# One square, sum, root and reciprocal per chunk of 1024 columns, instead of one per half of 512, in a recommendation tower

### Which function is being tuned?

```python
def layer_norm(x, g, b):
    m = jnp.mean(x, axis=-1, keepdims=True)
    v = jnp.mean(jnp.square(x - m), axis=-1, keepdims=True)
    return (x - m) * jax.lax.rsqrt(v + EPS) * g + b
e = jnp.stack([tbl_0[ids[:, 0]], ..., tbl_25[ids[:, 25]]], axis=1)      # 2048 x 26 x 64
x = layer_norm(dense_t @ Wd.T, gd, bd)                                  # 2048 x 128
y = layer_norm(jnp.einsum('bnd,ed->bne', e, Ws), gs, bs)                # 2048 x 26 x 128
y = jnp.einsum('bne,pn->bep', y, Wsi)                                   # 2048 x 128 x 32
y = layer_norm(y, gsi, bsi)                                             # over the 32
T = jnp.concatenate([x[:, None, :], jnp.swapaxes(y, 1, 2)], axis=1)     # 2048 x 33 x 128
Z = jnp.einsum('bnd,bmd->bnm', T, T)
out = layer_norm(Z[:, TRIL_I, TRIL_J] @ Wl.T, gl, bl)                   # masked to 384 columns
h = jnp.concatenate([out, dense_t], axis=1)
h = jnp.maximum(h @ W_top1 + b_top1, 0.0)
h = jnp.maximum(h @ W_top2 + b_top2, 0.0)
y = h @ W_top3
```

### What was edited?

Squares, sums, root and reciprocal of a chunk are each one instruction over both halves; the semaphores count once per chunk. The products into `T` stay two, one per half, and both follow the one reciprocal.

```diff
--- before.py
+++ after.py
@@ -913,12 +913,13 @@
                     if early:
                         z_copy(c, 0)
                     if exists(t):
-                        for h in range(2):
-                            act.wait_ge(y_full, 2 * n + h + 1)
-
-                            if later(2 * n + h - 1):
-                                act.wait_ge(ssq_ready, 2 * n + h - 1)
-                            nc.scalar.activation(sq[:, h, :], pY[:, h, :], ACT.Square).then_inc(sq_ready, 1)
+                        act.wait_ge(y_full, 2 * n + 2)
+
+                        if later(n):
+                            act.wait_ge(ssq_ready, n)
+                        nc.scalar.activation(sq[:, :, :].rearrange("e h b -> e (h b)"),
+                                             pY[:, :, :].rearrange("e h b -> e (h b)"), ACT.Square)\
+                            .then_inc(sq_ready, 1)
                     if c == 3 and u == 0 and exists(t - 4):
                         act.wait_ge(top_full, i - 1)
                         copy(y_sb[:, bass.ds(TB * (t - 4), 2 * TB)], pW[0:1, 0:256]).then_inc(y_ready, 1)
@@ -934,13 +935,13 @@
                         copy(cz[:, 256:384].rearrange("b (s r c) -> b s r c", r=8, c=8), rects(v, 8))\
                             .then_inc(cz_act, 1)
                     if exists(t):
-                        for h in range(2):
-                            act.wait_ge(ssq_ready, 2 * n + h + 1)
-
-                            if later(2 * n + h - 1):
-                                act.wait_ge(rstd2_ready, 2 * n + h - 1)
-                            nc.scalar.activation(sd2[:, h, :], ssq[:, h, :], ACT.Sqrt, bias=eps[:, 1:2])\
-                                .then_inc(sd2_ready, 1)
+                        act.wait_ge(ssq_ready, n + 1)
+
+                        if later(n):
+                            act.wait_ge(rstd2_ready, n)
+                        nc.scalar.activation(sd2[:, :, :].rearrange("e h b -> e (h b)"),
+                                             ssq[:, :, :].rearrange("e h b -> e (h b)"), ACT.Sqrt, bias=eps[:, 1:2])\
+                            .then_inc(sd2_ready, 1)
                     if c == 0 and is_tile(t, 0):
                         mixed(0, 1, 1)
                         for q in range(4):
@@ -1218,20 +1219,22 @@
                     V.tensor_scalar(z_sb[:, :], pW[:, 0:DIMS], mv[:, 0:1], rstd3[:, 0:1], ALU.subtract, ALU.mult)\
                         .then_inc(z_ready, 1)
 
-                def sum_squares(n, h):
+                def sum_squares(n):
                     if not exists(t):
                         return
-                    dve.wait_ge(sq_ready, 2 * n + h + 1)
-                    V.tensor_reduce(ssq[:, h, :], sq[:, h, :].rearrange("e (b p) -> e b p", p=P), X, ALU.add)\
+                    dve.wait_ge(sq_ready, n + 1)
+                    V.tensor_reduce(ssq[:, :, :].rearrange("e h b -> e (h b)"),
+                                    sq[:, :, :].rearrange("e h (b p) -> e (h b) p", p=P), X, ALU.add)\
                         .then_inc(ssq_ready, 1)
 
                 def normalize(c, n, h):
 
                     if not exists(t):
                         return
-                    dve.wait_ge(sd2_ready, 2 * n + h + 1)
-                    V.reciprocal(rstd2[:, h, :], sd2[:, h, :]).then_inc(rstd2_ready, 1)
-                    dve.wait_ge(rstd2_ready, 2 * n + h + 1)
+                    if h == 0:
+                        dve.wait_ge(sd2_ready, n + 1)
+                        V.reciprocal(rstd2[:, :, :], sd2[:, :, :]).then_inc(rstd2_ready, 1)
+                        dve.wait_ge(rstd2_ready, n + 1)
 
                     if later(8 * t + 2 * c + h - 7):
                         dve.wait_ge(z_full, 8 * t + 2 * c + h - 7)
@@ -1277,8 +1280,7 @@
                         ln1_scale(1)
                     if c == 3:
                         pairs_rest()
-                    sum_squares(n, 0)
-                    sum_squares(n, 1)
+                    sum_squares(n)
                     normalize(c, n, 0)
                     if c == 0 and is_tile(t, 0):
 
```

### Where does the old version spend its time?

The page is one execution under the profiler, slowest core; times in us unless marked ns, Lnnn a source line. Parts: engine busy times, 40 slices in busy tenths (PEclk is TensorE's granted clock), DMA queues, the critical chain, the costliest instruction groups (busy, mean ns, idle before and its releaser), DMA issues.

```text
span 636.3 us, 16798 instructions
## 1 busy us (share of the span) xinstructions
PE 536.2 (84%) x6611; PEld 429.8 (68%) x6611; DVE 456.0 (72%) x967; ACT 330.4 (52%) x838; POOL 401.1 (63%) x425
## 2 busy tenths in 40 slices
PE   3765763859799978999999969999999699988887
PEld 3753643648587856877777748786878487866665
DVE  5533492956979793989797939897979498986610
ACT  0601252535666573666665626666666366655522
POOL 6777777777777777777777777777777773000000
PEclk9867775878699997999999979999999899997999
DMA  6716172472666674575657664847485738262210
GB/s 188 218 26 131 28 148 30 79 151 43 154 80 153 82 160 55 129 105 133 100 136 98 150 81 82 152 96 138 105 129 122 109 48 171 56 126 55 36 37 2
DMA packets 146672, 65.58 MB, mean 103 GB/s; under 512 B 131151, under 2 KB 132049, under 8 KB 146593
## 3 DMA queue, kind: packets, MB, share of 16 engines
q1 hardware_dynamic: 133282, 50.85, 37.9%
q0 software_dynamic: 13312, 13.66, 14.6%
HBM read 41.92 MB, written 22.55 MB: 101 GB/s over the span
## 4 chain that ended last, share of the span: by engine, by line
POOL 59%; issue 20%; PE 9%; DVE 6%; DMA 3%; ACT 2%; DVEq 0%; SPq 0%; ACTq 0%
POOL e_sb L401 59%; PE pW L621 2%; DVE ssq L1225 1%; PE pY L577 1%; DMA z_dram<-zs 1%; DVE m_lo L1255 1%; DMA e_sb<-tbl,idx_all 1%; PE pM L557 1%; PE pA L658 1%; ACT m_hi L778 1%; PE pW L658 1%; DVE ege L1123 1%; DVE m_lo L1253 1%; DVE es_sb L1152 1%; PE pA L694 1%
## 5 line engine op out<-in xcount | busy, mean ns | idle before, releaser
L401 POOL DMA_INDIRECT e_sb<-tbl,idx_all x416 | 400.0, 962 | 129.0 <-issue 126.5
L778 ACT ACTIVATE m_hi<-pM 64x512 fp32r<-64x512 f32 x128 | 75.5, 589 | 56.2 <-PE pM L557 54.6
L1253 DVE TENSOR_TENSOR m_lo<-pM,m_hi 64x512 fp32r<-64x512 f32 x64 | 43.2, 675 | 79.5 <-ACT m_hi L778 75.0
L921 ACT ACTIVATE sq<-pY 128x512 f32<-128x512 f32 x128 | 74.9, 598 | 40.7 <-PE pY L577 37.9
L1238 DVE TENSOR_TENSOR T<-pY,rstd 128x512 f32<-128x512 f32 x128 | 88.6, 692 | 4.4
L1225 DVE TENSOR_REDUCE ssq<-sq 128x16 f32<-128x512 f32 x128 | 82.0, 679 | 13.0 <-ACT sq L921 12.2
L557 PE MATMUL pM<-mixw,en_sb 104*128 104x128 f32 x512 | 74.4, 292 | 5.5 <-DMA en_sb<-e_dram 5.5
L557 PEld LDWEIGHTS pM<-mixw,en_sb 104*128 104x128 f32 x512 | 71.0, 207 | 11.0 <-DMA en_sb<-e_dram 6.7
L517 PE MATMUL pA<-ident,e_sb 128*128 128x128 f32 x208 | 37.1, 328 | 41.1 <-DMA e_sb<-tbl,idx_all 41.1
L492 PE MATMUL pZ<-T 128*32 128x34 f32 x4096 | 60.3, 201 | 10.9 <-DVE T L1238 10.9
L492 PEld LDWEIGHTS pZ<-T 128*32 128x32 f32 x4096 | 45.9, 113 | 33.9 <-DVE T L1238 14.0
(11 more groups left out here) (168 smaller groups left out, 795.6 us busy)
## 6 DMA issues: line engine op xcount, KB each, us to landing
e_dram<-es_sb SPq DMA_DIRECT2D x32, 416.0 KB
en_sb<-e_dram SPq DMA_DIRECT2D x32, 416.0 KB
z_dram<-zs SPq DMA_DIRECT2D x32, 272.0 KB
zb<-z_dram SPq DMA_DIRECT2D x16, 544.0 KB, 3.6
e_sb<-tbl,idx_all POOLq DMA_INDIRECT x416, 2.5
dt_all<-dT SPq DMA_DIRECT2D x2, 1024.0 KB, 6.7
wl<-WlT SPq DMA_DIRECT2D x1, 1024.0 KB
w<-W SPq DMA_DIRECT2D x2, 512.0 KB
```

What stands on the lines that cost most here:

```text
L401: pool.indirect_dma_start(out=e_sb[v][:, n * D:(n + 1) * D], out_offset=None, in_=tables[n], in_offset=bass.IndirectOffsetOnAxis(ap=idx_al ...
L778: return nc.scalar.activation(out, in_, ACT.Copy, **k)
L921: nc.scalar.activation(sq[:, h, :], pY[:, h, :], ACT.Square).then_inc(sq_ready, 1)
L1253: V.tensor_tensor(m0_lo[0:D, :], pM[0:D, :], m0_hi[0:D, :], ALU.subtract).then_inc(m_rest, 1)
```

### How long did it take before?

| | before |
|---|---|
| time, median of 3 runs | 640.19 us (639.27 to 641.22) |
| time of the profiled execution | 638.1 us |
| its span | 636.3 us |
| TensorE busy | 536.2 us (84%) |
| VectorE busy | 456.0 us (72%) |
| GpSimd busy | 401.1 us (63%), all before about 532 us |
| ScalarE busy | 330.4 us (52%) |
| mean granted TensorE clock | 0.916 of full speed |

### What happened to the run time?

The edit cost 0.95% of the run time.

The changed kernel took 644.41 us (median of 7 runs, 642.53 to 647.09) against 639.00 us for the kernel before (7 runs, 637.65 to 641.22): 5.4 us slower by the medians. The ratios in this document compare fast runs alone; here it is 1.0095 with a 95% interval of 1.006 to 1.0129, which is 6.1 us, between 3.8 and 8.2. So the loss is clear of noise, under 1% of the time, and its size is known to about 2 us. The profiled execution of the changed kernel took 647.1 us with a span of 645.4 us, its slowest run; the one of before took 638.1 us with a span of 636.3 us. So the spans of the two traces lie 9.1 us apart where the medians lie 5.4 us apart, and their sizes are to be read with that in mind.

A forecast was written before the change was run, and what follows sets the result against it. GpSimd's gather, 32.5 us per tile, was taken to set the pace until about 500 us, hiding the loss. Behind it 3.5 us lost less 1.7 us gained gave +1.8 us: 642.0 us, range 638.3 to 648.0.

The forecast's parts named there:

- one term of the sum: TensorE waiting less for the gather and reaching the last transposes earlier, taken as a gain of 1.7 us.
- the loss per tile: Two or a little more exposed chunks of four were to cost 1.4 us per tile.
- Until about 500 us the gather sets the pace and the slack takes the loss: Up to the last gather, about 531 us, tiles of 31.5 us stay under the gather's 32.5 us.
- 2.5 us of margin at the release of the gather's buffer: VectorE releases the gather buffer some 2.5 us ahead of need; about 1.4 us of that go.
- A loss of 1.4 us per tile, 31.5 us in all: Engines other than the gather, at about 30 us per tile, lose 1.4 us and need 31.5 us.
- The sum's late start: On VectorE the sum starts about 0.5 us later, since the square needs both halves and takes about 1.1 us.
- exposed chunks: Chunks paying the added latency, 0.6 us each; 0.1 us where VectorE is behind or TensorE has a backlog.
- The saved reciprocal: On VectorE one reciprocal per chunk goes, about 0.27 us to its successor.
- the place that was meant: TensorE's eight transposes behind its 4.71 us wait for the gather, 1.97 us at low clock against 1.09 us.
- A later TensorE waits less for the gather and comes to the last transposes up to 2 us earlier, taken as 1.7 us: At TensorE's last gather waits, less waiting, perhaps without the low clock, was to give back 1.7 us.
- the credit: The 1.7 us gain expected from TensorE reaching the last transposes earlier.
- Behind the last gather two tiles and the tail pay 3.5 us: After the last gather, about 531 us, nothing hides the loss: 2 x 1.4 + 0.7 = 3.5 us.

### Why the prediction came out as it did

The forecast was 642.0 us, slower as the likeliest side, with 638.3 to 648.0 us; it is 644.4 us against 639.0 us. Side and range held, the range because it was wide: the loss was forecast as 1.8 us and is 5.4 us, three times that, since one term of the sum had the wrong sign and the loss per tile was too small.

**The main cause.** Joining the halves takes away the overlap between ScalarE and VectorE inside a chunk. One square over both halves takes 1.02 us where a half took 0.60, it needs TensorE's second half as well, and the sum cannot start before it has ended: VectorE idles 0.78 us for it on average, 50.0 us in all where it was 12.2 us. One root over both halves can only run when the whole sum is done, and VectorE idles 0.39 us for it in each of the 64 chunks, where before the first root ran under the second sum. VectorE and ScalarE are busy 7.3 and 26.9 us less, but the products come later, the first of a chunk by 1.16 us in the one that was looked at. With the gather halved (13 of 26 tables from the third tile on), so that it hides nothing, the change costs 27.1 us (599.3 against 626.4); root and reciprocal alone cost 13.4 us of it and the square alone 12.6 us.

**Until about 500 us the gather sets the pace and the slack takes the loss: right in the main.** With all 26 tables gathered the loss is 5.4 us; with only 13 gathered from the third tile on it is 27.1 us. Free of the gather the kernel before needs 30.7 us a tile and the changed one 32.6 us. The gather needs 32.5 us at the least and averaged 32.9 us in the kernel before, since single instructions of it take up to 1.7 us; the forecast had 32.5 us. So nearly all of the slack is used. It did not take everything: the forecast had 2.5 us of margin at the release of the gather's buffer, of which 1.4 us go, but in the tightest tiles of the kernel before the margin was 1.4 us, and in one tile of the changed kernel GpSimd waited 2.4 us for the buffer. Its last gather instruction began at 533.9 instead of 530.1 us in the two profiled executions; most of that comes from gather instructions that took longer, which the runs don't tie to the change.

**A loss of 1.4 us per tile, 31.5 us in all: too small.** It is 1.87 us with the gather out of the way (65.1 against 61.4 us per pair). Three pieces were mis-sized or left out:
- The sum's late start was put at 0.5 us. It is 0.64 us in one chunk, and VectorE's waits for the square are 1.02, 0.48, 0 and 1.77 us in the four chunks of the tile from 512 us on: three exposed chunks where the forecast counted two or a little more (the 1.77 us fell into a stretch of low clock; the same chunk of the other tiles from 205 us on showed 0.97 to 1.23 us).
- The saved reciprocal was put at 0.27 us. The one that is left grows with its 32 columns from 246 to 353 ns, so about 0.17 us of the 0.27 are left. An exposed chunk was to lose 0.6 us and lost 0.87 us net where it was measured.
- What stands behind the product in VectorE's queue was not in the sum. The products of the first layer norm become late, and TensorE waits for them 15.1 us between 100 and 500 us, a wait that the kernel before does not have. Either part of the change alone makes about half of it (7.6 us with root and reciprocal joined, 8.9 us with the square joined).

On what joining can save, the Trainium skill, "VectorE: DVE Perf Modes", section "The TRN2 errata — SBUF-src ops pay a fixed extra latency per instruction", says that operations with a source in SBUF pay a fixed cost per instruction. It advises tiles of 512 elements or more, so that it is paid seldom, and its table gives ScalarE 172 cycles and one per element at 1.2 GHz from PSUM to SBUF. The trace agrees on the slope, 1023 - 598 = 425 ns for 512 more columns against an estimate of 427 ns by the table. It shows how little is left to win above 512: two sums of 512 columns back to back took 1.28 us, one of 1024 took 1.22 us.

**A later TensorE waits less for the gather and comes to the last transposes up to 2 us earlier, taken as 1.7 us: wrong, and the step that failed.** The low clock did go at the place that was meant: the eight transposes took 1.09 us instead of 1.97 us, behind a wait of 1.57 instead of 4.71 us. But TensorE then reached the last transposes at 541.5 us, not earlier than the 536.9 us of before but 4.6 us later. Of these, 2.8 us are the gather, on which both kernels wait at the transposes before. The other 1.9 us are the tile in between, 36.05 instead of 34.18 us. In the kernel before the low clock behind the long wait cost 1.6 us of that tile (8.29 us from the start of these transposes to the pair products that follow on them, against 6.68 us for the same work at full clock with half the gather). In the changed kernel the clock fell once more at the end of the tile, which the forecast did not have, and cost 1.6 us too. Without either fall the tiles are 32.6 and 34.5 us, just what the kernels with half the gather show for a tile of this kind: tiles alternate there, 32.6 and 28.8 us before, 34.5 and 30.6 us after. The forecast took each tile as 31.5 us. And the credit would have come to nothing without the second fall as well: 1.6 us given back are less than the 1.9 us that the tile loses.

**Behind the last gather two tiles and the tail pay 3.5 us: not settled.** Behind the last transposes the changed kernel lost 4.5 us between the two profiled executions (103.9 against 99.4 us) and 1.8 us in the pair with half the gather (102.5 against 100.7 us). In the first pair the changed kernel had more low clock there: it was granted 0.83 and then 0.91 in two stretches of 20 us from 581.5 us on, the kernel before 0.83 and 1.00 in those from 576.9 us on. With 1.8 to 4.5 us for this term an estimate leaves 0.9 to 3.6 us of the 5.4 us for all that comes ahead of the last transposes, where the forecast had a gain of 1.7 us. How a median run splits was not measured.

### What carries over to other kernels?

Two engines that hand halves of one chunk to each other hide their latencies under each other; joining the halves saves a fixed part per instruction (here 0.06 us on a sum, 0.17 us on a reciprocal) and exposes the wait of each engine for the other in turn (here 0.4 to 1.2 us for the square in three chunks of four and 0.39 us for the root in each). Look at what stands behind the late result in the in-order queue, since it becomes late as well. And where another engine sets the pace, measure the price with that pace taken away: 5.4 us, whose parts are hard to tell from noise, became 27.1 us, of which the two parts account for 13.4 and 12.6 us.

### What did the hardware show that was not expected?

The granted clock of TensorE fell once without a long wait before it. In the trace of the kernel after (stretches: busy time of each engine, granted clock, DMA share, GB/s):

```profile
510.00:536.50 26.50, 24.27 (x375) 20.12 (x368) 22.30 (x41) 15.74 (x38) 19.01 (x20) 1.00 0.48 98
536.50:541.50 5.00, 4.81 (x14) 3.32 (x13) 2.79 (x6) 1.64 (x4) 0.00 (x0) 0.66 1.16 169
541.50:575.00 33.50, 30.26 (x404) 23.43 (x403) 26.98 (x49) 18.32 (x44) 0.00 (x0) 1.00 0.38 78
```

TensorE had been busy 24.27 of 26.5 us and was granted 0.66 for the next 5 us, part of them thus at the lower of its levels of 1.2 and 2.4 GHz. The longest wait of TensorE from 506 to 537 us was 1.3 us. The same work, from the second half's projection to the transposes, took 4.73 us there and 3.17 us at full clock in the changed kernel with half the gather. In the kernel before the clock fell to 0.58 from 502 to 506 us, there behind a wait of 4.71 us, and cost 1.6 us as well, so the two falls cancel between the traces. What sets off the fall without a long wait stays open.

The gather instructions of 0.94 us that took up to 1.75 us all ran while VectorE scaled a tile, as said above; behind 270 us there were eight in the changed kernel and two in the kernel before. Why one is long and another is not stays open too.
